# A vision tower on one core: when the attention weights are loaded, where the first plain scores go, and who clears the buffers

## What was changed

The table, the first layer's projection weights and pvec are loaded during the token stage, once GpSimd has read its inputs; the output weights follow when the token stage's VectorE and GpSimd parts are done; the second layer's weights and vecs follow behind all rows. All rows are loaded by SP. The class row's turn and projection (on, proj) move from steps -29, -27 to -13, -12. In odd steps before 0, the plain scores go to banks 0 and 1 of psT instead of banks 5 and 6, TensorE waits for the reduction two steps back, and SJ has a copy per parity. The clears of MS, VC, VB and VA move from VectorE to GpSimd, behind the class row's root.

```diff
@@ CLASS_AT
-    dict(stat=-34, norm=-33, tokens=-32, k=-31, sums=-31, root=-31, v=-30, scale=-30, on=-29, kturn=-28, proj=-27),
+    dict(stat=-34, norm=-33, tokens=-32, k=-31, sums=-31, root=-31, v=-30, scale=-30, kturn=-28, on=-13, proj=-12),
@@ order of the buffers
-        wqkv = [sb(f"wqkv{n}", [P, KC, 3 * C], F32, att) for n in range(2)]
-        wout = [sb(f"wout{n}", [P, KC, C], F32, att) for n in range(2)]
+        wqkv, wout = [], []
+        wqkv.append(sb("wqkv0", [P, KC, 3 * C], F32, att))
+        pvec = sb("pvec", [P, 20 + 4 * P], F32, att)
+        wout.append(sb("wout0", [P, KC, C], F32, att))
+        wqkv.append(sb("wqkv1", [P, KC, 3 * C], F32, att))
+        wout.append(sb("wout1", [P, KC, C], F32, att))
         vecs = sb("vecs", [P, 3 * C], F32, att)
-        pvec = sb("pvec", [P, 20 + 4 * P], F32, att)
...
-        SJ = sb("SJ", [P, 2, 2, T], BF16, att)
+        SJ = sb("SJ", [P, 4, 2, T], BF16, att)
@@ SP
-            for q in range(CH // 2):
+            sp.wait_ge(pool_step, G0_STEPS)
+            sp.wait_ge(h_one, 5)
+            sp.dma_start(tableb[:, :], A["tableb"]).then_inc(in_tabb, 16)
+            sp.dma_start(wqkv[0][:, :, :], A["wqkv"][0].rearrange("(k p) f -> p k f", p=P)).then_inc(in_w[0], 16)
+            sp.dma_start(pvec[:, :], A["pvec"]).then_inc(in_pvec, 16)
+            for q in range(CH - 1):
                 for n in range(2):
                     load_rows(sp, q, n)
-
             sp.wait_ge(z_done, CH)
             sp.wait_ge(zi_done, CH)
-            sp.dma_start(tableb[:, :], A["tableb"]).then_inc(in_tabb, 16)
-            sp.dma_start(wqkv[0][:, :, :], A["wqkv"][0].rearrange("(k p) f -> p k f", p=P)).then_inc(in_w[0], 16)
-            sp.dma_start(pvec[:, :], A["pvec"]).then_inc(in_vec, 16)
-            sp.dma_start(vecs[:, :], A["vecs"]).then_inc(in_vec, 16)
             sp.dma_start(wout[0][:, :, :], A["wout"][0].rearrange("(k p) f -> p k f", p=P)).then_inc(in_wo[0], 16)
             for n in range(2):
-                load_rows(sp, CH - 2, n)
-            load_rows(sp, CH - 1, 0)
+                load_rows(sp, CH - 1, n)
+            sp.wait_ge(x_ps, 2 * CH)
             sp.dma_start(wqkv[1][:, :, :], A["wqkv"][1].rearrange("(k p) f -> p k f", p=P)).then_inc(in_w[1], 16)
             sp.dma_start(wout[1][:, :, :], A["wout"][1].rearrange("(k p) f -> p k f", p=P)).then_inc(in_wo[1], 16)
+            sp.dma_start(vecs[:, :], A["vecs"]).then_inc(in_vecs, 16)
             for n in range(2):
 
                 if n == 0:
@@
 
             return 1 if layer_of(n) == 0 else 0
 
-        def score_ps(n, h, j):
+        def apart(s):
+
+            return s < 0 and s % 2 == 1
+
+        def score_bank(s, h):
+
+            return psT[:, h % 2, :] if apart(s) else bank(5 + h % 2)
+
+        def score_ps(s, n, h, j):
 
             if layer_of(n) == 0:
-                return bank(5 + h % 2)[:, j * (1 + P):j * (1 + P) + 1 + (j + 1) * P]
-            return bank(5 + h % 2)[:, j * SEQ:(j + 1) * SEQ]
+                return score_bank(s, h)[:, j * (1 + P):j * (1 + P) + 1 + (j + 1) * P]
+            return score_bank(s, h)[:, j * SEQ:(j + 1) * SEQ]
 
         def score_t_ps(n, h, i):
 
@@
                 if (s - SCORE_AT) % 8 == 0:
                     pe.wait_ge(*taken("qturn" if layer_of(m) == 0 else "qp", m))
                     pe.wait_ge(col0, m + 1)
-                after(pe, s_max, s - SCORE_AT)
+                after(pe, s_max, s - SCORE_AT - (s < 0))
             if n is not None:
                 if p == 0:
                     pe.wait_ge(*taken("mx", n))
@@
                                   query_of(n, h, slice(q0, T)), start=True, stop=False, skip_group_check=True)
                 if m is not None:
                     for h in (2 * r, 2 * r + 1):
-                        mm = pe.matmul(score_ps(m, h, i), query_of(m, h, slice(1 + i * P, 1 + (i + 1) * P)),
+                        mm = pe.matmul(score_ps(s, m, h, i), query_of(m, h, slice(1 + i * P, 1 + (i + 1) * P)),
                                        key_of(m, h, slice(0, 1 + (i + 1) * P) if layer_of(m) == 0 else slice(1, T)),
                                        start=True, stop=True, skip_group_check=True)
                     if i == 1:
@@ dve_max: SJ and the scores by step
-                            e = dve.tensor_tensor_reduce(SJ[:, h % 2, j, 0:1 + (j + 1) * P], score_ps(n, h, j),
+                            e = dve.tensor_tensor_reduce(SJ[:, 2 * (s % 2) + h % 2, j, 0:1 + (j + 1) * P], score_ps(s, n, h, j),
...
@@ dve_clear becomes pool_clear, with the same body
-                    dve_clear(dve)
...
+        def pool_clear(pool):
+
+            pool.memset(MS[:, :, :], 0.0).then_inc(cleared, 1)
+            for n in range(2):
+                pool.memset(VC[n][:, :, :], 0.0).then_inc(cleared, 1)
+                pool.memset(VB[n][:, :, :], 0.0).then_inc(cleared, 1)
+            for n in range(NVA):
+                pool.memset(VA[n][:, :, :, :], 0.0).then_inc(cleared, 1)
+            pool.wait_ge(cleared, 5 + NVA)
...
@@ pool_attention
-            pool.wait_ge(in_vec, 32)
+            pool.wait_ge(in_pvec, 16)
             pool.wait_ge(in_ln, 64)
+            pool.wait_ge(x_ps, 2 * CH)
             pool.memset(half[:, :], -0.5).then_inc(h_one, 1)
...
+                if s == CLASS_AT[0]["norm"]:
+                    pool_clear(pool)
...
@@ scalar
-            load_rows(act, CH - 1, 1)
             act_attention(act)
```

More of the change, by code:

```diff
@@ L433, in bass_vit_tower @@
         cleared = sem("cleared"); z_done = sem("z_done"); zi_done = sem("zi_done")
-        in_w = [sem(f"in_wqkv{n}") for n in range(2)]; in_wo = [sem(f"in_wout{n}") for n in range(2)]; in_vec = sem("in_vec")
+        in_w = [sem(f"in_wqkv{n}") for n in range(2)]; in_wo = [sem(f"in_wout{n}") for n in range(2)]; in_pvec = sem("in_pvec"); in_vecs = sem("in_vecs")
         b_full = [sem(f"b_full{n}") for n in range(3)]; b_done = [sem(f"b_done{n}") for n in range(3)]
@@ L1179, in act_attention @@
         def act_attention(act):
-            act.wait_ge(in_vec, 32)
+            act.wait_ge(in_pvec, 16)
             for s in range(FIRST, LAST):
@@ L1377, in dve_max @@
                     else:
-                        e = dve.tensor_reduce(NM[n % 2][:, :, c:c + 1], bank(5 + h % 2)[:, :].rearrange("p (j q) -> p j q", j=2),
+                        e = dve.tensor_reduce(NM[n % 2][:, :, c:c + 1], score_bank(s, h).rearrange("p (j q) -> p j q", j=2),
                                               AX, ALU.max)
@@ L1465, in dve_second_out @@
                 dve.tensor_scalar(tile_n(n, j), tile_n(n, j), mv3[:, j, 0:1], rstd3[:, j, :], ALU.subtract, ALU.mult).then_inc(r_hn, 1)
[L1467 to L1480, removed]
         def dve_scales(dve):
-            dve.wait_ge(in_vec, 32)
+            dve.wait_ge(in_pvec, 16)
             dve.tensor_scalar(pk[:, 0:2], pvec[:, 6:8], pvec[:, 0:1], None, ALU.mult).then_inc(scales, 1)
@@ L1631, in pool_affine @@
             k = AFFINE[n]
+            pool.wait_ge(in_vecs, 16)
             pool.wait_ge(normed, NORM[n] + 1)
@@ L1793, in pool_second @@
             pool.tensor_tensor(n2, n2, over(lnv[:, C:2 * C], 1, 2), ALU.add).then_inc(r_hb, 1)
+        def pool_clear(pool):
[6 more added lines that the diff above has]
+            pool.wait_ge(cleared, 5 + NVA)
+            for n in range(NVA):
+                pool.memset(VA[n][:, :, :, D:D + 1], 1.0).then_inc(cleared, 1)
+            for n in range(2):
+                pool.tensor_copy(VB[n][:, :, D:D + 1],
+                                tab("own").rearrange("p (h d) -> p h d", d=D)[:, :, 0:1]).then_inc(cleared, 1)
         def pool_attention(pool):
-            pool.wait_ge(in_vec, 32)
+            pool.wait_ge(in_pvec, 16)
             pool.wait_ge(in_ln, 64)
+            pool.wait_ge(x_ps, 2 * CH)
             pool.memset(half[:, :], -0.5).then_inc(h_one, 1)
```

## What the kernel has to compute

```
h = tok(log_dt, inv_A_real, A_imag, B_ri, C=x, 256)      # K = 2 Re(sum_n C B exp(log(dA) l))
h = concatenate([cls_tok, h], axis=1)                     # (8, 257, 256)
h = h + attn(layernorm(h), W_kqv, W_proj, ...)            # 16 heads, rotary, rms norm, causal
h = h + ffn(layernorm(h), ...)                            # layer norm, 16 heads (no mask), then
#   moe: idx = argmax(hn2 @ gate_w + gate_b); relu(hn2 @ w1[idx] + b1) @ w2[idx] + b2
```

## Baseline

| | |
|---|---|
| time before, median of 3 runs | 968.14 us (968.01 to 971.96) |
| the profiled execution | 974.39 us, span 972.4 us |
| PE, PEld busy | 748.7 us (77%), 549.0 us (56%) |
| DVE, ACT, POOL busy | 490.8 (50%), 325.7 (33%), 358.5 us (37%) |
| plain scores, PE L795 | 1024 matmuls, 150.0 us |
| transposed scores, PE L791 | 1024 matmuls, 154.5 us |
| DMA | 42.00 MB, mean 43 GB/s |

### Its profile

One profiled execution on the slowest core, in us unless ns is written; L12 is line 12 of the kernel. 1 busy time (PEld: TensorE's weight loads), 2 busy tenths in 40 slices (PEclk: granted clock), 3 DMA queues, 4 the chain that ended last, 5 costly groups with the idle time before them and its releaser, 6 DMA issues.

```text
span 972.4 us, 19125 instructions
## 1 busy us (share of the span) xinstructions
PE 748.7 (77%) x7124; PEld 549.0 (56%) x7125; DVE 490.8 (50%) x1547; ACT 325.7 (33%) x509; POOL 358.5 (37%) x469
## 2 busy tenths in 40 slices
PE   0046476788689788898888999988885299999996
PEld 0046143455455556665565666665543298888885
DVE  8993435654754565655346445435213443343332
ACT  0001131554554454343434434433331132223220
POOL 6682150442653444552333542422213112222221
PEclk9999985897899799999999999999896599999998
DMA  3017510000000000000000000000006931111110
GB/s 107 0 34 198 193 52 0 1 1 1 2 1 2 1 2 1 2 1 1 2 1 23 1 23 23 1 23 23 23 23 216 345 117 43 57 49 44 38 48 1
DMA packets 31780, 42.00 MB, mean 43 GB/s; under 512 B 14003, under 2 KB 22732, under 8 KB 31440
## 3 DMA queue, kind: packets, MB, share of 16 engines
q1 hardware_dynamic: 25456, 29.03, 9.2%
q0 software_dynamic: 3072, 8.42, 3.0%
q10 hardware_dynamic: 3168, 3.41, 1.2%
HBM read 31.90 MB, written 9.99 MB: 43 GB/s over the span
## 4 chain that ended last, share of the span: by engine, by line
PE 62%; DVE 19%; DMA 8%; issue 6%; ACT 3%; POOL 2%; ACTq 0%; DVEq 0%; POOLq 0%
PE psT L791 9%; PE psB L822 7%; PE psT L979 5%; PE psB L993 5%; PE psB L795 5%; DMA rows<-x_rows,idx 4%; PE psB L816 4%; PE psT L682 3%; PE psB L704 3%; DMA out<-rows 3%; PE psB L873 3%; DVE SJ L1374 2%; PE psB L692 2%; PE psB L742 2%; DVE NM L1378 2%
## 5 line engine op out<-in xcount | busy, mean ns | idle before, releaser
L791 PE MATMUL psT<-QF,KM 32*128 32x257 f32 (+2 forms) x1024 | 154.5, 392 | 23.6 <-ACT PT L1140 9.3
L795 PE MATMUL psB<-KM,QF 32*128 32x256 f32 (+2 forms) x1024 | 150.0, 414 | 7.3 <-DVE NM L1374 6.5
L1378 DVE TENSOR_REDUCE NM<-psB 128x2 f32<-128x512 f32 x128 | 82.5, 687 | 112.7 <-PE psB L795 112.7
L1374 DVE CUSTOM_DVE_ANT_0 SJ<-psB,tableb 128x129 bf16<-128x129 f32 (+1 forms) x256 | 76.4, 356 | 101.7 <-PE psB L795 101.5
L791 PEld LDWEIGHTS psT<-QF,KM 32*128 32x128 f32 x1024 | 81.8, 194 | 63.1 <-issue 36.7
L795 PEld LDWEIGHTS psB<-KM,QF 32*128 32x128 f32 x1024 | 88.3, 200 | 13.9 <-DVE NM L1374 10.6
L1142 ACT ACTIVATE PT<-psT 128x1028 f32<-128x1028 f32 x64 | 65.8, 1028 | 87.9 <-PE psT L802 78.2
L979 PE MATMUL psT<-xT,rows 128*128 128x128 f32 x768 | 93.3, 282 | 0.0
L979 PEld LDWEIGHTS psT<-xT,rows 128*128 128x128 f32 x768 | 90.3, 197 | 0.9
L1610 DVE TENSOR_SCALAR rows<-psT,b1t 128x128 f32<-128x128 f32 x192 | 54.1, 345 | 68.2 <-PE psT L979 68.2
L993 PE MATMUL psB<-w,rows 128*128 x384 | 86.7, 380 | 0.0
(11 more groups left out here) (326 smaller groups left out, 1428.9 us busy)
## 6 DMA issues: line engine op xcount, KB each, us to landing
w<-in_w SPq DMA_DIRECT2D x8, 1024.0 KB, 13.4
w1a<-in_w SPq DMA_DIRECT2D x8, 512.0 KB, 7.0
w1b<-in_w SPq DMA_DIRECT2D x8, 512.0 KB, 13.9
x_rows<-rows SPq DMA_DIRECT2D x7, 513.0 KB, 4.0
x_lane<-xs_sb ACTq DMA_DIRECT2D x32, 64.0 KB, 2.4
rows<-x_lane SPq DMA_DIRECT2D x28, 64.0 KB, 2.5
wqkv<-in_wqkv SPq DMA_DIRECT2D x2, 768.0 KB, 6.5
x_rows<-rows ACTq DMA_DIRECT2D x2, 513.0 KB, 10.5
```

Of the source, the lines that this page charges most:

```text
L791: pe.matmul(score_t_ps(n, h, i), key_of(n, h, slice(1 + i * P, 1 + (i + 1) * P)), query_of(n, h, slice(q0, T)), start=True, stop=False, sk ...
L795: mm = pe.matmul(score_ps(m, h, i), query_of(m, h, slice(1 + i * P, 1 + (i + 1) * P)), key_of(m, h, slice(0, 1 + (i + 1) * P) if layer_of( ...
L1374: e = dve.tensor_tensor_reduce(SJ[:, h % 2, j, 0:1 + (j + 1) * P], score_ps(n, h, j), tabb("mask")[:, P * (1 - j):T], 1.0, NEG, ALU.add, A ...
L1378: e = dve.tensor_reduce(NM[n % 2][:, :, c:c + 1], bank(5 + h % 2)[:, :].rearrange("p (j q) -> p j q", j=2), AX, ALU.max)
```

## On the chip

Change in run time: -1.2%.

The changed kernel takes 958.11 us (median of 20 runs, 955.18 to 970.91), the kernel before 970.0 us in the runs beside it: a ratio of 0.9884, 95% interval 0.9862 to 0.9906, or 11.3 us (0.0116 x 970.0). The profiled execution has a span of 956.0 us instead of 972.4. Executions of one kernel can lie some 10 us apart, the longer ones at a lower mean granted clock of TensorE (the changed kernel: 17 of 20 runs at 955.18 to 962.41 us and 0.921 to 0.929 of full speed, three at 967.60 to 970.91 us and 0.912 to 0.914), so the ratios carry the verdicts, and stages are read from the traces.

A forecast was written before the change was run, and what follows sets the result against it. From the last token groups to the first pair's first transposed scores, a chain of latencies, not one engine, was taken to bound the kernel; 4 + 8.7 - 1.5 + 5 - 1, about 15 us, takes 968 to 953 us, range 945 to 961.

The forecast's parts named there:

- the forecast had 12.7: Way to a pair's first statistics: about 4 us from the token matmuls plus 8.7 us from the class chain.
- Pauses of the token matmuls: Token stage: TensorE pauses of 1.92 and 2.51 us while weights load; earlier loads take back about 4 us.
- ScalarE's copy of the class row's turned tokens (hnTc) another 6 us earlier: Class chain: without row loads on ScalarE and big loads in the stores' way, hnTc comes about 6 us earlier.
- The clears on GpSimd lie beside the class chain: Clears of some 6 us on VectorE, moved to GpSimd, end about when the first pair's root is due; 1 us lost.
- The first pair's root, which the forecast feared for: Slower case: GpSimd's longer clears hold this root while second-layer weights delay the rows; 974 us, chance of slower 0.02.
- Class projection behind: Class chain: first statistics directly behind the scale save 2.7 us; the projection moved behind gives about 1.5 us back.
- Two bank pairs: Plain scores: TensorE waits 6.5 us for VectorE's reductions; a second bank pair overlaps the two and gains 5 us.
- A start that comes earlier moves the end by about as much: Behind the latency chain: a long, mostly TensorE-filled pipeline, so its end should move by about as much as its start.

## Looking back

### Why the prediction was right in its time, and which steps of it were wrong

The forecast was 953 us, 15 us off 968, range 945 to 961. Measured: 958.11 us beside 970.0, a ratio of 0.9884 (0.9862 to 0.9906), 11.3 us. Direction and range held; the sum was too large by some 4 us, and not all of its steps stood. That it came no further off is in part luck: in the traces 8.7 us were gained at the first statistics of a pair where the forecast had 12.7, and 2.6 us were added between the first transposed scores and the second pair's exponential, for which the forecast had no term.

**The main cause** of the gain is the shorter way from the token stage to the first transposed scores of the first pair, 13.1 us shorter in the profiled executions (160.22 instead of 173.35 us), and two parts of the change carry it. With the loads alone put back in the old order the kernel took 966.31 us (ratio 0.9959, 0.9931 to 0.9988); with one bank pair alone it took 966.33 us (0.9954, 0.9926 to 0.9982). Each part is worth about 7 us of the 11.3 (0.0075 and 0.0070 x 970). The two add up to more than the whole, but the intervals of these ratios are 4 to 6 us wide, so whether the parts depend on each other is not shown.

- *Pauses of the token matmuls, 4 us taken back*: right. TensorE's waits without a releaser fell from 6.0 to 1.5 us, and what follows started 4.5 us earlier; with the old order they were 4.4 us, with the loads early, in this kernel and four variants of it, 1.3 to 2.7. What the pause itself is no run shows; that it goes with the loads is shown.
- *ScalarE's copy of the class row's turned tokens (hnTc) another 6 us earlier, since ScalarE no longer waits for its stores*: wrong. It came 5.9 us earlier in all (99.54 instead of 105.48), the 4.5 of the pauses included. In place of ScalarE's wait stood a new one: VectorE's scaling of the class row, ahead of hnTc, took 5.17 us instead of 0.41.
- *The clears on GpSimd lie beside the class chain, 0 to 2 us lost*: the step that failed. They were not beside it: VectorE's scaling stood still for all nine of them. With the clears moved to a later place on GpSimd, behind the second pair's inverse roots, the scaling took 0.41 us again and another scaling, beside the clears now, took 5.16. The size of the clears was fine (5.1 us for the nine on GpSimd, about 6 for all before on VectorE); what was missed is that they keep VectorE from a plain scaling of rows. The first pair's root, which the forecast feared for, they did not hold: GpSimd had idled 7.65 us when it came to it. The trace before already had the sign: a smaller VectorE operation of the same kind (msq, 128x64) took 1.29 us beside a multiplication on GpSimd, ending 0.05 us behind it (128.97 and 128.92), and 0.20 us at 148.48 with GpSimd idle. The Trainium skill, "SBUF — State Buffer", section "Who interferes with whom", states that a copy or tensor_scalar (the operation of these scalings) of VectorE can take the port pair that it shares with GpSimd, and that whoever has the pair first blocks the other fully for the whole instruction. The trace agrees that one waits for the other (5.17 and 5.16 us instead of 0.41), and here the wait lasted through nine instructions of GpSimd, not one; that it is this port no run here shows.
- *Class projection behind: 2.7 us off the way to the first statistics, 1.5 back later*: about right in the rows. Put back alone it cost 2.0 us on that way and gave 1.3 back. In the time its worth is not shown: 967.77 us, but at a ratio of 0.9941 (0.9902 to 0.9981) that overlaps the changed kernel's.
- *Two bank pairs, 5 us*: right for the ramp. From the first plain to the first transposed score it is 28.7 us instead of 34.1, and with one pair alone 33.3.
- *A start that comes earlier moves the end by about as much*: wrong, in both directions. With the clears later, the first statistics started 3.8 us earlier, and the class exponential of the second pair, a mark on ScalarE behind the ramp, at 199.02 instead of 198.97: nothing left. With the loads in the old order, 2.3 us at the first statistics became 6.3 at the same exponential. Between the two lies a stretch in which TensorE is granted 0.50 (1.2 GHz). It lasted 27.3 us before, 20.5 in the changed kernel, 23.9 with the loads in the old order and 23.9 with the clears later, where it began 3.4 us earlier and ended at the same time. So the held scaling, 4.8 us by its row, cost nothing that shows in the time: 956.68 us with the hold moved off the first pair's chain (ratio 0.9861, 0.9826 to 0.9897). Behind that exponential leads did carry on: the 15.8 us between the kernel before and the changed one were 15.9 at the last pair, 8.4 us with one bank pair were 8.5, and 6.3 with the loads in the old order were 6.5. They did not with the class projection put back (2.2 us became 7.4) and with the clears back on VectorE (3.1 became 8.3), in executions with a mean clock of 0.912 and 0.914.

Open: whether the clears are better on GpSimd than on VectorE. With them back on VectorE the first statistics started 2.5 us earlier, yet the kernel took 964.32 us (0.9915, 0.9887 to 0.9943), at a lower clock in the attention stage; the interval overlaps that of the changed kernel.

### What to carry to other kernels

Before work is moved to an idle engine, ask what that engine shares with those on the chain, and put the moved work beside operations that the shared thing doesn't hold. Look in the trace for a VectorE row that is many times longer than its like while GpSimd is busy. In a ramp of short operations a lead at the start is not yet a gain at the end: the early loads and the second bank pair were worth about 7 us each, while 3.8 us at the first statistics alone were worth nothing that can be measured; in the traces they were lost where TensorE's clock was low. Read a lead at several marks on the way, the first statistics, the first scores, a later pair, before calling it a gain.

### What the runs showed of the hardware that was not expected

- A VectorE scaling of 128x256 f32, 0.41 us alone, took 5.17 us when it started 0.08 us behind the first of nine back-to-back clears on GpSimd (5.16 us in another place), and the trace books the wait as busy time of VectorE, not as idle time with a releaser. VectorE's sum by rows can therefore hold waits.
- The same 348 matmuls from the first transposed score to the second pair's exponential took 38.77 us at a granted clock of 0.91 and 42.20 to 42.23 us at 0.84, in kernels whose ramps ended within 1.3 us of each other (160.2, 159.9 and 158.9 us).
- The clock's return to 1.00 came while TensorE worked on the turn of the third pair's rows, its projections and plain scores (from 148.3 us on in the changed kernel, rise at 155.8), and it did not follow the start of that work at a fixed distance: 7.5 us in the changed kernel, 11.1 with the clears later (from 144.7, rise at 155.8 again), 11.3 with the loads in the old order, 5.2 with the class projection put back.
